# 127 rows instead of 128 in the last six gather groups of each propagation pass of a graph network

## The edit

Each pass's loop over pairs of groups is split in two. Pairs 1 to 3 gather 128 rows per column as before; pairs 4 to 6 (groups 8 to 13, columns 224 to 391) gather 127, partitions 0 to 126. It holds for the ten passes; the gathers of the norm that follows keep 128 rows. `FULL` is 127 and `REST` 216, so `PAD_PAIR` is 4. Partition 127 of the buffers keeps the rows of an earlier group there, and VectorE multiplies them by the padding's weight of 0, as it did the padding's row.

```diff
+PAD_PAIR = -(-REST // (2 * U))
...
-            def gather_group(table, width, s, i, b):
+            def gather_group(table, width, s, i, b, rows_of=P):
                 pool.wait_ge(idx_loaded[b], 16 * (PAIRS * s + i + 1))
                 passed()
                 for t in range(U):
-                    pool.indirect_dma_start(got[b][:, t, 0:width], None, table,
-                                            OFF(ap=idx[b][:, t:t + 1], axis=0)).then_inc(gathered[b][t // CH], 16)
+                    pool.indirect_dma_start(got[b][0:rows_of, t, 0:width], None, table,
+                                            OFF(ap=idx[b][0:rows_of, t:t + 1], axis=0)).then_inc(gathered[b][t // CH], 16)
...
             def one_pass(table, width, s):
                 for b in range(2):
                     gather_group(table, width, s, 0, b)
-                with pool.Fori(1, PAIRS) as i:
-                    for b in range(2):
-                        pool.wait_ge(scanned, T * s + U * (2 * i + b - 1))
-                        gather_group(table, width, s, i, b)
+                for first, last, rows_of in ((1, PAD_PAIR, P), (PAD_PAIR, PAIRS, FULL)):
+                    with pool.Fori(first, last) as i:
+                        for b in range(2):
+                            pool.wait_ge(scanned, T * s + U * (2 * i + b - 1))
+                            gather_group(table, width, s, i, b, rows_of)
```

## The computation

```python
def step(h, _):
    msgs = h[edge_src] * edge_weight[:, None]
    agg = jax.ops.segment_sum(msgs, edge_dst, num_segments=N_NODES)
    h_new = (1.0 - ALPHA) * agg + ALPHA * x
    return (h_new, None)
h, _ = jax.lax.scan(step, x, None, length=K)      # K = 10
x = _layernorm(x + h)
# then x = _layernorm(x + message_passing(x, edge_attr, src, dst, weights))
```

## Where the time went without the edit

| what | value |
|---|---|
| time, median of 3 runs | 8753.54 us (8752.48 to 8761.42) |
| profiled execution, span | 8758.0 us |
| GpSimd (POOL) busy | 6411.5 us, 73% |
| VectorE (DVE) busy | 3663.1 us, 42% |
| TensorE (PE) busy | 2255.3 us, 26% |
| ScalarE (ACT) busy | 1076.8 us, 12% |
| software DMA queue q0 | 246192 packets, 16.5% of 16 engines |

### Profiler output for the unedited kernel

One profiled execution on the slowest core, in us unless ns is written; L12 is line 12 of the kernel. 1 busy time (PEld: TensorE's weight loads), 2 busy tenths in 40 slices (PEclk: granted clock), 3 DMA queues, 4 the chain that ended last, 5 costly groups with the idle time before them and its releaser, 6 DMA issues. The chain is left out here.

```text
span 8758.0 us, 73179 instructions
## 1 busy us (share of the span) xinstructions
PE 2255.3 (26%) x9842; PEld 1890.6 (22%) x9842; DVE 3663.1 (42%) x10288; ACT 1076.8 (12%) x2494; POOL 6411.5 (73%) x6304
## 2 busy tenths in 40 slices
PE   1210000000000000000000000048976566666588
PEld 1100000000000000000000000037765555555476
DVE  2212333333333333333333333347743343343488
ACT  0000000000000000000000000024432223223244
POOL 4777767777777777777777777777477777777676
PEclk6555555555555555555555555555565655565555
DMA  9222222222222222222222222235322222222233
GB/s 54 45 12 51 51 47 52 51 56 48 55 53 49 52 51 52 51 52 55 49 55 50 52 51 52 59 81 120 87 40 36 36 37 35 36 36 34 59 95 88
DMA packets 837294, 464.32 MB, mean 53 GB/s; under 512 B 576764, under 2 KB 716124, under 8 KB 837062
## 3 DMA queue, kind: packets, MB, share of 16 engines
q0 software_dynamic: 246192, 193.84, 16.5%
q1 hardware_dynamic: 587824, 268.97, 13.4%
q10 hardware_dynamic: 3174, 0.48, 0.0%
HBM read 267.95 MB, written 214.00 MB: 55 GB/s over the span
## 5 line engine op out<-in xcount | busy, mean ns | idle before, releaser
L616 POOL DMA_INDIRECT got<-run_sums,idx x3920 | 3780.0, 964 | 1219.5 <-issue 1202.7
L967 DVE SCALAR_TENSOR_TENSOR sums<-sums,same,got 128x64 f32<-128x64 f32 x3920 | 1120.9, 286 | 632.1 <-DVE got L1008 201.8
L1307 PE MATMUL ps<-sums,carry_sel 128*128 128x64 f32 x20 | 6.8, 446 | 5117.1 <-DVE sums L967 5117.1
L1006 DVE TENSOR_TENSOR got<-got,weight 128x256 f32<-128x256 f32 x882 | 375.3, 425 | 2045.7 <-DMA got<-run_sums,idx 2045.7
L1307 PEld LDWEIGHTS ps<-sums,carry_sel 128*128 128x128 f32 x20 | 5.0, 311 | 5119.2 <-issue 2607.2
L687 POOL DMA_INDIRECT aggr_src<-xw,m_add x392 | 647.3, 1651 | 181.5 <-issue 120.3
L730 ACT ACT_TABLE_LOAD x1 | 1.3, 1283 | 5672.7 <-DMA xw<-xa 5672.7
L1357 PEld LDWEIGHTS ps<-mean_h,xw 128*128 128x128 f32 x3136 | 604.9, 296 | 145.8 <-issue 145.8
L1357 PE MATMUL ps<-mean_h,xw 128*128 128x1 f32 x3136 | 613.5, 326 | 0.0
L674 POOL DMA_INDIRECT xw<-x,m_src x392 | 387.1, 987 | 227.3 <-issue 118.6
L607 POOL DMA_INDIRECT xa<-row_slot,lp_slot x392 | 381.3, 973 | 217.3 <-issue 217.3
(11 more groups left out here) (158 smaller groups left out, 4853.0 us busy)
## 6 DMA issues: line engine op xcount, KB each, us to landing
run_sums<-sums SPq DMA_DIRECT2D x980, 128.0 KB, 2.1
got<-run_sums,idx POOLq DMA_INDIRECT x3920, 2.6
xw<-x SPq DMA_DIRECT2D x98, 256.0 KB, 2.9
xw<-xa SPq DMA_DIRECT2D x14, 896.0 KB, 8.5
x<-sums SPq DMA_DIRECT2D x14, 896.0 KB, 4.5
aggr_src<-xw SPq DMA_DIRECT2D x49, 256.0 KB, 2.5
xw<-edge_attr SPq DMA_DIRECT2D x196, 64.0 KB
msg_sums<-xw SPq DMA_DIRECT2D x98, 128.0 KB, 1.9
```

The costliest lines, as they stand in the source:

```text
L616: pool.indirect_dma_start(got[b][:, t, 0:width], None, table, OFF(ap=idx[b][:, t:t + 1], axis=0)).then_inc(gathered[b][t // CH], 16)
L967: V.scalar_tensor_tensor(sums[b][:, t, :], prev, same[:, ds(g * U + t, 1)], got[b][:, t, 0:D], ALU.mult, ALU.add).then_inc(scanned, 1)
L1006: V.tensor_tensor(rows_c, rows_c, bc(weight9[:, at], D), ALU.mult).then_inc(scaled, 1)
```

## Expected

The prediction took GpSimd's back-to-back gathers to bound the kernel. Ten drains adding 35 us, less up to 12.4 us saved, gave about 8780 us, with a range of 8738 to 9000 us.

## On the chip

Run time went up by 30.9%.

The changed kernel took 11456.24 us (median of 3, 11453.5 to 11460.2) against 8753.54 us before: 1.3087 times as long, 95% interval 1.3063 to 1.311. Leaving one row of padding out of 1680 gathers cost 2703 us.

What follows compares the result with a forecast made beforehand.

Steps and rivals of the forecast that it cites:

- What bounds the kernel: In a propagation pass GpSimd issues 392 gathers back to back, 1.25 us each, 490 of the 503 us between passes.
- The saving of at most 12.4 us: In the 1680 trimmed gathers, cost proportional to rows would save 7.4 ns each; near nothing if cost is mostly fixed.
- the rows land on one engine: In each trimmed gather, 127 rows don't divide over DMA engines; packets take 3.7 us on one, landing some 3.5 us later.
- The drain at the end of each pass: At each pass's end VectorE waits for the last chunk, landing some 3.5 us later; ten drains give +35 us.
- the cost of writing the descriptors: On GpSimd, unevenly spread descriptors might be written more slowly; each 0.1 us more costs 168 us, so the range reaches up.

## Looking back

### Why the direction was right and the size was not

The prediction was slower, 8780 us with 9000 us as the upper end; 11456 us came out.

- **What bounds the kernel: right.** GpSimd's stream of gathers paced every pass before (1.25 us per gather, 392 of them in a pass of 503 us), and nearly all of the added time lies in it.
- **The saving of at most 12.4 us, from 7.4 ns per row: did not come.** A row less saves nothing by itself. Gathers of 112 rows instead of 128 in the same groups (they leave real edges out) brought the kernel to 8726.64 us from 8753.99 us, 27 us for sixteen rows where 7.4 ns per row would have given 198 us. They take one row off every engine's list.
- **127 divides by no number from 2 to 16, so the rows land on one engine: right.** The packet records of a 127-row gather show eight data packets back to back in place of sixteen packets of 8 rows. With 126 rows, which divide by 14, the kernel took 8836.58 us.
- **The drain at the end of each pass, where VectorE waits for the last rows, +35 us in ten passes: right in kind, too large.** From the end of the last gather's issue to VectorE's start it is 4.38 us instead of 1.85; GpSimd's idle time before the ten carry scatters grew by 22 us. The estimate of 3.5 us per drain put the packet time of a 128-row gather, 3.7 us summed over the engines, onto one engine; the eight data packets of one 127-row gather took 2.3 us. Rows did land 3.6 us later after the start of their gather (6.2 us against 2.6), close to the forecast 3.5, but that is luck: 1.6 us of it is the longer instruction.
- **The step that failed: the cost of writing the descriptors.** The sum left GpSimd's time per gather as it was and named a slower one only as a reason for the wide upper end ("each 0.1 us more costs 168 us"). That upper end, 9000 us, left room for 220 us / 1680 = 0.13 us per gather. The term was nearly the whole result. GpSimd took 2.54 us for a 127-row gather instead of 0.944 us, 1.6 us more, and 1680 of them are 2.7 ms: the gathers' busy time rose by 2667.5 us of the 2696.5 us between the spans, the drains gave 22 us and the idle time before the gathers 8 us.

**The main cause:** each of the 1680 gathers of 127 rows held GpSimd, the engine that sets the pace, for 2.54 us instead of 0.944 us. Each of the 16 DMA engines works through a list of entries. The rows are dealt out over the largest number of lists up to 16 that divides them, and GpSimd's gather fills all 16 lists to equal depth, real rows on the lists in use and fillers of 4 B on the others. The depth is the number of entries on each list, rows / lists in use, and GpSimd pays about 13.3 ns per level of it: (2.55 - 1.27) us / (127 - 31) levels, from gathers of 127 and of 31 rows set singly between 128-row gathers. 128 rows are 8 levels deep; 127 rows are 127. That the levels count and not the rows is shown by pairs of equal depth: 122 rows on two lists take 1.68 us and 61 rows on one take 1.67; 124 rows and 31 rows take 1.28 and 1.27. That the split loop has next to no part in it is shown by the kernel with the loop split and 128 rows kept, 8760.99 us against 8753.99 us, 7 us (ratio 0.9999 to 1.0018). What stays open is how a level's 13.3 ns divide over its entries, real or filler: every gather here has 16 entries per level.

By the Trainium skill, "DMA: Bandwidth & Descriptors", section "Why a DMA increments its semaphore by 16 and not by 1", the count of engines is the largest divisor up to 16. The sizes of the packets of the fourteen row counts tried here agree with it. With depth as the measure, their times lie within 0.05 us each of 0.837 us + 13.4 ns x depth.

One could have had the size only by having a gather of an uneven count to measure; every gather that the profile of before prices has 128 rows. What it could have told is the risk: the change put a new shape on the engine that sets the time, 1680 times, for a gain of at most 12 us.

### What to carry to other kernels

Before trimming rows off a gather that GpSimd issues, divide: what counts is rows / k, with k the largest divisor up to 16. Of the counts tried here only the multiples of 16 took less time than 128 rows, and little less (112 rows instead of 128: about 0.3% of this kernel); one row off 128 more than doubles the instruction. Where a gather is short of a round count, let it fetch the padding.

### What the runs showed beyond that

- A gather has a large fixed part. 64 rows took 0.90 us and 128 rows 0.94 us, so nearly all of the time of a gather whose rows divide by 16 is independent of its rows.
- Fillers are traffic too: the 127-row gathers moved 7364 B more each than those of 128 rows, and the software queue's packets took 33.6% of 16 engines instead of 18.6%, while GpSimd issued fewer than half as many gathers per us.
- Depth isn't all of it. Beyond 0.837 us + 13.4 ns x depth, counts on one list took some 0.01 to 0.02 us, on two 0.02, on four 0.03 (124 rows), and on 5, 11, 14 or 15 lists 0.04 to 0.05. So 120 rows, 8 deep like 128, took 0.99 us, and the kernel with 126 rows was 83 us over before where depth gave 22 and the split loop 7. No run here tells where that comes from.
